# Second product of an expert's last tile (77 rows): rows on the moving side, turned back during the next expert

**Profile.** One profiled execution on the slowest core, in us unless ns is written; L12 is line 12 of the kernel. 1 busy time (PEld: TensorE's weight loads), 2 busy tenths in 40 slices (PEclk: granted clock), 3 DMA queues, 4 the chain that ended last, 5 costly groups with the idle time before them and its releaser, 6 DMA issues.

```text
span 2950.0 us, 71451 instructions
## 1 busy us (share of the span) xinstructions
PE 2833.4 (96%) x25794; PEld 2166.1 (73%) x25794; DVE 2069.3 (70%) x5429; ACT 1709.5 (58%) x4291; POOL 1783.9 (60%) x2188
## 2 busy tenths in 40 slices
PE   6999999999999999489999999999999999999998
PEld 5888888888888888456767767676676767767676
DVE  5888888888888888547566565666657566575664
ACT  5888888888888888434444444444444344444443
POOL 3666666666666666545556555555655556555563
PEclk9999999999999999789999999999999999999999
DMA  2443333333333333275657666576666657656562
GB/s 72 121 108 91 91 91 90 91 91 91 91 91 91 90 91 85 58 147 113 117 111 121 126 110 121 115 118 124 117 124 111 126 108 122 127 111 121 110 121 31
DMA packets 506293, 308.68 MB, mean 105 GB/s; under 512 B 354508, under 2 KB 454580, under 8 KB 505908
## 3 DMA queue, kind: packets, MB, share of 16 engines
q1 hardware_dynamic: 436820, 221.48, 31.5%
q0 software_dynamic: 69120, 82.62, 19.0%
HBM read 164.67 MB, written 76.02 MB: 82 GB/s over the span
## 4 chain that ended last, share of the span: by engine, by line
PE 53%; DVE 2%; issue 1%; ACT 1%; DMA 1%; POOL 0%; SPq 0%; ACTq 0%; POOLq 0%; DVEq 0%
PE ps_s L729 9%; PE ps_s L730 8%; PE ps_s L731 8%; PE ps_t L731 6%; PE ps_t L730 6%; PE ps_t L729 6%; PE ps_v L731 3%; PE ps_v L730 3%; PE ps_v L729 3%; PE ps_c L731 1%; PE ps_c L729 1%; PE ps_c L730 1%; ACT sb_g L681 1%; DVE sb_h_lo L1202 1%; DVE sb_z L1213 0%
## 5 line engine op out<-in xcount | busy, mean ns | idle before, releaser
L681 ACT ACTIVATE sb_g<-ps_s,sb_b1e 128x512 f32<-128x512 f32 (+1 forms) x768 | 458.7, 602 | 384.7 <-PE ps_s L731 279.5
L543 POOL DMA_INDIRECT sb_xg<-token_rows,sb_gidx x320 | 364.1, 1138 | 395.9 <-DVE sb_gidx L1183 308.1
L580 ACT ACTIVATE sb_xg<-ps_s,sb_mn 128x77 f32<-128x77 f32 x2048 | 469.4, 341 | 159.6 <-DVE sb_mn L989 157.4
L729 PE MATMUL ps_s<-sb_xT,sb_w_hi 128*128 128x512 f16 (+1 forms) x1536 | 520.7, 339 | 42.5 <-DMA sb_xT<-sb_xg 24.9
L533 POOL DMA_INDIRECT out_x<-sb_y,sb_toki x320 | 503.4, 1573 | 66.3 <-issue 66.3
L730 PE MATMUL ps_s<-sb_xT,sb_w_hi 128*128 128x512 f16 (+1 forms) x1536 | 518.6, 338 | 0.0
L731 PE MATMUL ps_s<-sb_xT,sb_w_lo 128*128 128x512 f16 (+1 forms) x1536 | 518.5, 338 | 0.0
L691 ACT ACTIVATE sb_y<-sb_z,sb_eww 128x256 f32<-128x256 f32 x320 | 162.5, 508 | 587.4 <-DVE sb_z L1213 585.3
L1202 DVE TENSOR_TENSOR sb_h_lo<-sb_g,sb_h_hi 128x512 f16<-128x512 f32 (+1 forms) x768 | 462.4, 602 | 26.4
L457 POOL TENSOR_TENSOR sb_xg<-sb_xg,sb_gp 128x616 f32<-128x616 f32 x256 | 355.5, 1389 | 157.0 <-ACT sb_xg L580 152.6
L729 PE MATMUL ps_t<-sb_w_hi,sb_h_hi 128*128 128x256 f16 x1536 | 418.7, 273 | 0.0
(11 more groups left out here) (171 smaller groups left out, 6652.2 us busy)
## 6 DMA issues: line engine op xcount, KB each, us to landing
sb_w1st<-in_w SPq DMA_DIRECT2D x32, 1024.0 KB, 5.2
sb_w2st<-in_w SPq DMA_DIRECT2D x32, 1024.0 KB, 5.8
sb_xin<-in_x SPq DMA_DIRECT2D x64, 256.0 KB
sb_res<-in_x SPq DMA_DIRECT2D x64, 256.0 KB, 3.2
out_x<-sb_x SPq DMA_DIRECT2D x64, 256.0 KB, 3.2
token_rows<-sb_rows SPq DMA_DIRECT2D x64, 256.0 KB, 2.5
sb_kblk<-sb_kc SPq DMA_DIRECT2D x512, 9.6 KB, 1.9
sb_xg<-token_rows,sb_gidx POOLq DMA_INDIRECT x320, 2.9
```

The lines of the kernel that those rows point to most:

```text
L543: pool.indirect_dma_start(xg[:, j, :], None, token_rows, bass.IndirectOffsetOnAxis(gidx[:, par, j:j + 1], 0)).then_inc(gathered[j], 16)
L580: ins = act.activation(ex[:, j % 2, SK * h:SK * h + SK], ps_s[:, h // HB, SK * (h % HB):SK * (h % HB) + SK], ACT.Exp, bias=mn[:, j % 2, h: ...
L681: act.activation(g32[:, f % 2, 0:n], up_bank(f)[:, 0:n], ACT.Gelu, bias=b1e[:, par, f:f + 1], scale=1.0 / WS).then_inc(gelu_done, 1)
L729: pe.matmul(o, a_hi, b_hi, start=first, stop=False)
```

**Old kernel.**

| | before |
|---|---|
| median of 3 | 2956.57 us |
| profiled execution, its own time | 2951.79 us |
| its span | 2950.0 us |
| mean granted TensorE clock | 0.99 |
| TensorE busy | 2833.4 us, 96% |
| VectorE busy | 2069.3 us, 70% |
| ScalarE busy | 1709.5 us, 58% |
| GpSimd busy | 1783.9 us, 60% |
| bias addition (line 1213), mean of one | 425 ns |
| scaling by the routing weight (line 691), mean of one | 508 ns |
| PE busy, tenths in 40 slices | 6999999999999999489999999999999999999998 |

**Reference program.**

```python
E, K, D, F = 32, 2, 256, 1024
C = int(math.ceil(T * K / E * 1.2))        # T = 64 * 256 rows, so C = 1229
...
xe = jnp.zeros((E, C, D), x.dtype).at[flat_e, pos_d].add(x_rep, mode='drop')
he = jax.nn.gelu(jnp.einsum('ecd,edf->ecf', xe, w1) + b1[:, None, :], approximate=False)
ye = jnp.einsum('ecf,efd->ecd', he, w2) + b2[:, None, :]
y_flat = ye[flat_e, jnp.minimum(pos, C - 1)] * valid[:, None].astype(x.dtype)
y = (y_flat.reshape(T, K, D) * w[..., None]).sum(axis=1)
```

**Modification.** The last tile's second product is computed turned: w2 is the stationary side and the 77 rows move, which gives two blocks of 128 output columns by 77 rows in one PSUM bank (48 matmuls of 77 columns). VectorE copies the result to a new SBUF buffer `yT`. After the second feature block of the next expert's first product TensorE turns the two blocks back by two float32 transposes into another bank; VectorE adds the bias after its first split of that expert, and ScalarE scales after its second gelu of that expert. After the last expert the same is done at the end.

```diff
@@ -46,6 +46,7 @@
 T = NB * S
 CAP = int(math.ceil(T * K / E * 1.2))
 NST = -(-CAP // P)
+NLAST = CAP - P * (NST - 1)
 ROWS = NST * P
 NWORDS = 3
 WS = 64.0
@@ -234,6 +235,7 @@
         y = sb("y", [P, NY, D])
         NZ = 3
         z = sb("z", [P, NZ, D])
+        yT = sb("yT", [P, DC, NLAST])
 
 
         ps_s = ps("s", [P, 2, 512])
@@ -285,6 +287,7 @@
         ew_done, eww_done, b2x_done, b1e_done = sem("ew_done"), sem("eww_done"), sem("b2x_done"), sem("b1e_done")
         b2_loaded, z_done = sem("b2_loaded"), sem("z_done")
         up_done, gelu_done, h_hi_done, h_lo_done = sem("up_done"), sem("gelu_done"), sem("h_hi_done"), sem("h_lo_done")
+        yT_copied, yT_turned = sem("yT_copied"), sem("yT_turned")
         down_done, y_done, carried = sem("down_done"), sem("y_done"), sem("carried")
         added = [sem(f"added{i}") for i in range(NY)]
 
@@ -323,7 +326,7 @@
             return ps_s[:, f % 2, :]
 
         def down_bank(j):
-            return (ps_t[:, 0:512], ps_t[:, 512:1024], ps_v[:, :])[j % 3] if j < 9 else ps_c[:, :]
+            return (ps_t[:, 0:512], ps_t[:, 512:1024], ps_v[:, :])[j % 3] if j < NST - 1 else ps_b[:, :]
 
         block = ctx.enter_context(nc.Block())
 
@@ -705,13 +708,15 @@
                 for g in range(2):
                     for f in range(FC):
                         gelu(e, par, g, f)
+                        if g == 0 and f == 1 and after(e):
+                            y_out(e - 1, 1 - par, NST - 1)
                 if more:
                     high_w1(e + 1, 1 - par)
                 for j in range(0, 4):
                     y_out(e, par, j)
                 for f in range(FC):
                     gelu(e, par, 2, f)
-                for j in range(4, NST):
+                for j in range(4, NST - 1):
                     y_out(e, par, j)
                     if more and j == 6:
                         high_w2(e + 1, 1 - par)
@@ -720,6 +725,7 @@
             high_w2(0, 0)
             for e in range(E):
                 one_expert(e, e % 2, e + 1 < E)
+            y_out(E - 1, (E - 1) % 2, NST - 1)
 
 
         @block.tensor
@@ -902,6 +908,27 @@
             steps(pe, one_step)
 
 
+            def turn_last(e):
+
+                pe.wait_ge(yT_copied, e + 1)
+                if after(e):
+                    pe.wait_ge(z_done, NST * e)
+                for k in range(DC):
+                    ins = pe.transpose(ps_b[0:NLAST, P * k:P * k + P], yT[:, k, :], ident)
+                ins.then_inc(yT_turned, 1)
+
+            def down_last(e, par):
+
+                g = len(GROUPS) - 1
+                at = P * (NST - 1) - GROUPS[g][0]
+                if after(e):
+                    pe.wait_ge(yT_copied, e)
+                for k in range(DC):
+                    for f in range(FC):
+                        ins = three(ps_c[:, NLAST * k:NLAST * (k + 1)], w2_hi[:, par, f, P * k:P * k + P], w2_lo[:, par, f, P * k:P * k + P],
+                                    h_hi[:, g % 2, f, at:at + NLAST], h_lo[:, g % 2, f, at:at + NLAST], f == 0, f == FC - 1)
+                ins.then_inc(down_done, 1)
+
             def up(e, par, g):
                 s0, n = GROUPS[g]
                 if g == 0:
@@ -915,6 +942,8 @@
                         ins = three(up_bank(f)[:, 0:n], w1_hi[:, par, k, P * f:P * f + P], w1_lo[:, par, k, P * f:P * f + P],
                                     xT[:, k, s0:s0 + n], xT[:, 2 + k, s0:s0 + n], k == 0, k == DC - 1)
                     ins.then_inc(up_done, 1)
+                    if g == 0 and f == 1 and after(e):
+                        turn_last(e - 1)
 
             def down(e, par, j):
 
@@ -940,11 +969,13 @@
                 for j in range(4):
                     down(e, par, j)
                 up(e, par, 2)
-                for j in range(4, NST):
+                for j in range(4, NST - 1):
                     down(e, par, j)
+                down_last(e, par)
 
             for e in range(E):
                 one_expert(e, e % 2)
+            turn_last(E - 1)
 
 
         @block.vector
@@ -1201,11 +1232,20 @@
                 dve.wait_ge(h_hi_done, m + 1)
                 dve.tensor_tensor(h_lo[:, g % 2, f, 0:n], g32[:, f % 2, 0:n], h_hi[:, g % 2, f, 0:n], ALU.subtract).then_inc(h_lo_done, 1)
 
+            def copy_last(e):
+                dve.wait_ge(down_done, NST * (e + 1))
+                if after(e):
+                    dve.wait_ge(yT_turned, e)
+                dve.tensor_copy(yT[:, :, :].rearrange("p k q -> p (k q)"), ps_c[:, 0:DC * NLAST]).then_inc(yT_copied, 1)
+
             def add_b2(e, par, j):
 
                 m = NST * e + j
                 n = min(P, CAP - P * j)
-                dve.wait_ge(down_done, m + 1)
+                if j < NST - 1:
+                    dve.wait_ge(down_done, m + 1)
+                else:
+                    dve.wait_ge(yT_turned, e + 1)
                 if j == 0:
                     dve.wait_ge(b2x_done, e + 1)
                 if after(m - NZ + 1):
@@ -1219,6 +1259,8 @@
                         dve.wait_ge(down_done, NST * e)
                     for f in range(FC):
                         split_h(e, g, f)
+                        if g == 0 and f == 0 and after(e):
+                            add_b2(e - 1, 1 - par, NST - 1)
                     if more and g == 0:
                         weights_of_rows(e + 1, 1 - par)
                 add_b2(e, par, 0)
@@ -1228,16 +1270,18 @@
                     add_b2(e, par, j)
                 for f in range(FC):
                     split_h(e, 2, f)
-                for j in range(4, NST):
+                for j in range(4, NST - 1):
                     add_b2(e, par, j)
                     if more and j == 7:
                         split_w2(e + 1, 1 - par)
+                copy_last(e)
 
             split_w1(0, 0)
             split_w2(0, 0)
             weights_of_rows(0, 0)
             for e in range(E):
                 one_expert(e, e % 2, e + 1 < E)
+            add_b2(E - 1, (E - 1) % 2, NST - 1)
 
 
 NAMES = {"x": "x", "ctx": "ctx_1024", "gp": "fside_BxSxS2_0", "mask": "mask_BxSxS2_ik1",
```

**Forecast.** TensorE was taken to bound the kernel at the last tile. Saving 0.88 us less 0.23 us for transposes nets 0.65 us an expert, 21 us over 32; 2956.6 - 21 + 1 gives about 2937 us, range 2930 to 2951 us.

**Effect.** Change in run time: -0.78%.

| | before | after |
|---|---|---|
| median of 6 runs | 2956.47 us | 2932.99 us |
| lowest to highest | 2950.24 to 2957.49 us | 2929.87 to 2934.32 us |
| span of the profiled execution | 2950.0 us | 2930.0 us |
| mean granted TensorE clock | 0.99 | 0.99 |

The ratio is 0.9922, with a 95% interval of 0.9909 to 0.9935. The kernel became 23.5 us faster.

A forecast was written before the change was run, and what follows sets the result against it.

The forecast's parts named there:

- TensorE bounds the kernel at this place, and what it saves is saved in the end.: At an expert's last tile TensorE runs without gaps, 2.62 us a tile; net saving 0.65 us an expert.
- 48 matmuls of 77 columns take about 1.74 us, from 0.036 us between starts in the attention stage.: Last tile: the 48 matmuls replace 24 taking 2.62 us, 0.88 us less; spacing read from fourteen attention-stage matmuls.
- the fear that a long run goes slower: Last tile: 48 matmuls of 77 columns may start further apart than fourteen do, eating part of the gain; no separate chance.
- The two transposes cost 0.23 us.: Added on TensorE for each expert: two float32 transposes of 128 columns, from four that took 0.46 us.
- VectorE's copy of the product, which the transposes read, is hidden.: The 154-column copy falls where VectorE waits for TensorE, done well before TensorE asks two feature blocks (2.6 us) later.
- The bias addition and the scaling fit into the gelu pipeline at next to no cost.: Next expert's gelus: addition 0.43 us, scaling 0.51 us against ScalarE's idle 0.61 us; at most 0.1 us an expert.
- About 1 us more once at the end.: At the kernel's very end the serial chain of copy, turn, addition and scaling adds about 1 us once.
- The strongest way to the other side: Held-back gelu stalls TensorE 0.94 us an expert, 0.3 us more than saved; kernel near 2966 us; no separate chance.

**Why the prediction was right.**

The prediction was 2937 us, in a range of 2930 to 2951 us; the kernel took 2932.99 us where the one before took 2956.47 us (ratio 0.9922, interval 0.9909 to 0.9935). The main cause of the 23.5 us is the number of columns that TensorE streams for an expert's last tile of 77 rows: 48 matmuls of 77 columns take 1.68 us where 24 of 256 took 2.62 us, 0.94 us less in each of 32 experts, on an engine that is never out of work there. The two transposes that turn the result back cost 0.22 us of it. With the new form kept whole but 128 columns moved instead of 77, which is 6144 columns in all as before, the tile took 2.68 us and the kernel was slower than before (ratio 1.0025, interval 1.0015 to 1.0035), so the exchange of the two sides by itself gives nothing.

- **TensorE bounds the kernel at this place, and what it saves is saved in the end.** Right. An expert's period, from one last tile to the next, fell from 52.26 to 51.52 us, 0.75 us, and 31 periods (23.2 us), the last expert's own tile (0.94 us) and the longer end (-0.74 us) sum to 23.4 us. TensorE's waits for other engines stayed at 9.6 us between 1400 and 2900 us.
- **48 matmuls of 77 columns take about 1.74 us, from 0.036 us between starts in the attention stage.** Right in kind, 0.06 us too high: they take 1.68 us, 0.035 us each. The 0.036 was the mean of only thirteen steps, some of which are longer (622.51 to 622.55 us, 0.04 us); the run of 48 has none such, so the fear that a long run goes slower was unfounded. Over 32 experts that is 2 us of the some 3.5 us by which the predicted gain (21 us less for the experts, 1 us more at the end) falls short of the 23.4 us of the trace. The 0.02 us an expert outside the tile and the turn is another 0.7 us, the rest is the transposes, the end and rounding.
- **The two transposes cost 0.23 us.** Right: 0.22 us. With them done twice the period grew by 0.23 us (51.75 us) and the kernel took 2938.0 us, ratio 0.9947.
- **VectorE's copy of the product, which the transposes read, is hidden.** Right: it ends 2.07 us before the transposes begin. With the turn put right behind the last tile, TensorE waited for it in every expert, the period was 52.17 us and only about 3 us of the gain were left (2950.02 us, ratio 0.9988, interval 0.9978 to 0.9998).
- **The bias addition and the scaling fit into the gelu pipeline at next to no cost.** The cost is right, the reckoning behind it in part luck. With these two moved and nothing else changed the ratio was 0.9999 (0.9989 to 1.0008) and the period 52.25 us, so the move neither costs nor gains anything that these runs could show. The prediction set the scaling's 0.51 us against ScalarE's idle 0.61 us before each gelu, but the scaling first waits 0.32 us for the addition, and the two don't fit: the third gelu came 0.12 us late there, and the two buffers took that up, as the prediction also said. In the kernel after it is not late, because the turn delays its matmuls by 0.22 us.
- **About 1 us more once at the end.** 0.74 us.

The strongest way to the other side, a gelu held back for the addition's and the scaling's whole time (0.94 us), needed TensorE to stall for it. It didn't: most of that time falls into ScalarE's idle 0.61 us, and of the 0.12 us that were over when the two were moved alone TensorE felt nothing, since it takes that gelu's buffer again only 0.31 us after the gelu's end.

The clock plays no part: the granted clock was 1.00 between 1400 and 2900 us in both traces, the 2.4 GHz level. The Trainium skill's page TensorE: Matmul & The Clock Gate, section Back-to-back issue gap, gives N / 2.4 + 2.5 ns as the distance of a matmul with N columns by itself at that level. The traces agree, and in a stream with a load for every matmul: 34.6 ns by it against 35.0 at 77 columns (1.68 us / 48), 55.8 against 55.8 at 128 (2.68 us / 48), 109.2 against 109.2 at 256 (2.62 us / 24). The same section says that this under-counts for short matmuls in a stream of weight loads and matmuls, where it gives about 81 ns a pair at 128 columns. The run with 128 columns, each matmul with its own load, doesn't show that.

What stays open is the gain in time, to some 4 us. The 23.5 us are the distance of two medians of six. Another 24 executions of the kernel before, timed with the experiments, had a median of 2952.36 us, only 19.4 us above the kernel after, which was not timed beside them. Beside them three kernels with the new product were: with 128 columns moved, with the transposes right behind the tile, and with the transposes done twice. From their periods, last tile and end they should lie 8.4 us above and 3.2 and 16.0 us under the kernel before; their medians lie 9.4 us above and 2.3 and 14.4 us under it. So the times follow the periods to within 2 us, and the kernel after can be expected some 22 to 23 us under the kernel before.

All three are a little slower than their periods say, and one thing fits that: in the two profiles with the old product (before, and the kernel before with only the addition and the scaling moved) the first expert's last tile starts at 1319.63 and 1317.96 us, in the four with the new one between 1320.98 and 1322.91 us, and the attention stage before it, whose code is the same, already ends later (at 1236.31 and 1236.12 us against 1237.03 to 1240.34 us). Whether that is chance was not tried; executions of the kernel before alone lie up to 8 us apart.

**What to carry to other kernels.**

When a tile is ragged, look at which side of the product is ragged. Unused columns of the stationary side saved TensorE nothing here (a matmul of 256 moving columns took 0.109 us with 77 stationary columns as with 128), while columns left out of the moving side saved their time (0.035 us for 77, 0.056 us for 128). Turning the product pays when the columns saved (6144 before, 3696 after) outweigh the turn back, and when TensorE finds other work while the result is copied out: here a gap of two feature blocks made the difference between about 23 us and about 3 us. Work that hangs behind such a turn can go into a pipeline of other engines if its own wait and its time together are no longer than the idle time there plus what the buffers hold: here 0.33 us of wait and 0.51 us of scaling against 0.61 us, to which the turn adds 0.22 us.

**What the hardware showed that was not expected.**

Weight loads didn't limit even the shortest matmuls. In the groups of instructions of the kernel after between 1400 and 2900 us (busy us and mean ns of one, then idle before), a load is listed with 100 ns, and yet 48 of them go by in 1.68 us:

```profile
L737 PEld LDWEIGHTS ps_c<-sb_h_hi,sb_w_lo 128*128 128x128 f16 x464 | 46.3, 100 | 0.0
...
L737 PE MATMUL ps_c<-sb_h_hi,sb_w_lo 128*128 128x77 f16 x464 | 51.5, 201 | 0.0
```

So neither a load's nor a matmul's listed duration says what it costs in a stream; only the distance between starts does. In the kernel before a load of 77 columns is even listed with more, 117 ns against 98 ns for one of 128, and the matmuls behind both start 0.109 us apart. A float32 transpose of 128 columns took 0.11 us, as much as a float16 matmul of 256. Behind a wait it took more: 0.28 us for two instead of 0.22.
